# The first quarter of x loaded in two halves by two queues, ahead of ScalarE's weight parts

## What was changed

The load of the first quarter of x is split by partitions: SyncE issues partitions 0 to 63, ScalarE's queue partitions 64 to 127, each as its first transfer. ScalarE's two weight parts are issued behind its half. The centring product of that quarter waits for both halves on one semaphore. SyncE's other transfers keep their order.

```diff
--- before.py
+++ after.py
@@ -286,8 +286,9 @@
                 c = slice(h * TPH, (h + 1) * TPH)
                 sp.dma_start(xt[:, c, :], x_tok[:, c, :]).then_inc(xt_in[h], 16)
 
-            for q in range(2):
-                sp.dma_start(quarter(xf, q), quarter(x_feat, q)).then_inc(xf_in[q], 16)
+
+            sp.dma_start(quarter(xf, 0)[0:P // 2, :], quarter(x_feat, 0)[0:P // 2, :]).then_inc(xf_in[0], 16)
+            sp.dma_start(quarter(xf, 1), quarter(x_feat, 1)).then_inc(xf_in[1], 16)
             load_part(0, 1)
             load_part(1, 1)
             load_weights_of_choices(0)
@@ -544,6 +545,7 @@
                                      scale=SCALE * SCALE).then_inc(sum_scaled, 1)
 
 
+            act.dma_start(quarter(xf, 0)[P // 2:P, :], quarter(x_feat, 0)[P // 2:P, :]).then_inc(xf_in[0], 16)
             for e in range(2):
                 act.dma_start(we[:, e, 0:CH * P], w_experts[:, e, 0:CH * P]).then_inc(we_part_in[e][0], 16)
             nc.scalar.activation(table[:, :], nc.const_aps.tensor(0.0, (P, 1), f32), ACT.Silu)
@@ -845,7 +847,7 @@
 
             def centre_x(q):
                 pe.wait_ge(centre_ready, 1)
-                pe.wait_ge(xf_in[q], 16)
+                pe.wait_ge(xf_in[q], 32 if q == 0 else 16)
                 nc.tensor.matmul(centred_bank(q)[:, 0:Q], centre[:, :], quarter(xf, q),
                                  start=True, stop=True).then_inc(centred, 1)
```

## The computation

```python
def experts(x, weights, ensembles, proj_in, proj_out):
    h = relu(einsum('edi,bsi->bsed', proj_in, x))
    o = einsum('eid,bsed->bsei', proj_out, h)
    gate = einsum('bks,bkse->bse', weights, one_hot(ensembles, 8))
    return einsum('bsei,bse->bsi', o, gate)

def ffn(x, wg, wu, wd):              # integer weights times 1/127
    return (silu(x @ wg.T) * (x @ wu.T)) @ wd.T

# x: (16, 64, 128), weights and ensembles: (16, 64, 64)
x = x + experts(layernorm(x), ctx, ids, proj_in, proj_out)
x = x + ffn(layernorm(x), w_gate, w_up, w_down)
```

## The kernel as it stood

| | |
|---|---|
| median of 3 runs | 74.57 us (74.39 to 74.83) |
| the profiled execution, its time | 74.89 us |
| its span in the trace | 73.1 us |
| TensorE matmul busy | 68.8 us (94%) |
| VectorE busy | 61.6 us (84%) |
| GpSimd busy | 52.7 us (72%) |
| ScalarE busy | 50.7 us (69%) |
| chain that ended last | PE 75%, DVE 8%, DMA 6%, ACT 3% |
| loads of 128 KB of x, issue to landing | 3.1 us (median of 2) |
| ScalarE's weight parts, issue to landing | 3.2 us (median of 2) |
| loads of 256 KB of cw, issue to landing | 5.6 us (median of 2) |

### One profiled run, no edit

The page is one execution under the profiler, slowest core; times in us unless marked ns, Lnnn a source line. Parts: engine busy times, 40 slices in busy tenths (PEclk is TensorE's granted clock), DMA queues, the critical chain, the costliest instruction groups (busy, mean ns, idle before and its releaser), DMA issues.

```text
span 73.1 us, 1255 instructions
## 1 busy us (share of the span) xinstructions
PE 68.8 (94%) x359; PEld 55.8 (76%) x359; DVE 61.6 (84%) x141; ACT 50.7 (69%) x108; POOL 52.7 (72%) x59
## 2 busy tenths in 40 slices
PE   5999998999979999999999999999999999999950
PEld 2158875888748787767888888888889999999940
DVE  0035999999999999999987999999998799959770
ACT  1728875997987976799893554698774277889700
POOL 5136669726999749899986293899999578958710
PEclk9999999999999999999999999999999999999998
DMA  0999999970000000000012000000000000002024
GB/s 4 256 309 262 290 387 396 401 288 26 0 0 0 0 0 13 4 0 0 1 40 103 0 0 0 0 0 13 0 0 0 0 0 0 0 0 77 4 72 144
DMA packets 3614, 5.65 MB, mean 77 GB/s; under 512 B 404, under 2 KB 1688, under 8 KB 3608
## 3 DMA queue, kind: packets, MB, share of 16 engines
q1 hardware_dynamic: 3320, 5.31, 21.2%
q10 hardware_dynamic: 288, 0.26, 1.1%
HBM read 5.05 MB, written 0.53 MB: 76 GB/s over the span
## 4 chain that ended last, share of the span: by engine, by line
PE 75%; DVE 8%; DMA 6%; ACT 3%; issue 2%; SPq 2%
PE hid L903 11%; PE hid L907 11%; PE hid L904 11%; PE outp L907 10%; PE outp L904 10%; PE outp L903 10%; DMA cw<-ctx_kt 6%; PE gate_ps L899 5%; DVE hl L714 4%; ACT hh L527 2%; DVE chl_ps L695 2%; PE tr_ps L867 1%; DVE chl L689 1%; SPq L283 1%; SPq L290 1%
## 5 line engine op out<-in xcount | busy, mean ns | idle before, releaser
L527 ACT ACTIVATE hh<-hid 128x512 fp32r<-128x512 f32 x31 | 18.3, 597 | 7.0 <-PE hid L907 6.0
L714 DVE SCALAR_TENSOR_TENSOR hl<-hid,hh 128x512 fp32r<-128x512 f32 x31 | 20.8, 680 | 0.9 <-ACT hh L527 0.8
L384 POOL TENSOR_TENSOR acc<-acc,gated 128x512 f32<-128x512 f32 (+1 forms) x14 | 17.3, 1237 | 5.1 <-DVE gated L725 4.9
L903 PE MATMUL hid<-nh,weh 128*128 128x512 f32 x29 | 12.1, 417 | 0.5 <-DVE hl L714 0.5
L907 PE MATMUL outp<-hl,weh 128*128 128x512 f32 (+1 forms) x32 | 12.3, 384 | 0.0
L904 PE MATMUL outp<-hh,wel 128*128 128x512 f32 (+1 forms) x32 | 12.3, 384 | 0.0
L903 PE MATMUL outp<-hh,weh 128*128 128x512 f32 (+1 forms) x32 | 12.3, 383 | 0.0
L907 PE MATMUL hid<-nl,weh 128*128 128x512 f32 x29 | 11.5, 395 | 0.0
L904 PE MATMUL hid<-nh,wel 128*128 128x512 f32 x29 | 11.3, 391 | 0.0
L521 ACT ACTIVATE gbc<-gate_ps 128x512 f32<-128x512 f32 x16 | 9.5, 591 | 1.4 <-PE gate_ps L899 1.4
L707 DVE SCALAR_TENSOR_TENSOR msk<-ids,chl_ps 128x512 fp32r<-128x512 int32 x15 | 10.0, 675 | 0.0
(11 more groups left out here) (119 smaller groups left out, 152.8 us busy)
## 6 DMA issues: line engine op xcount, KB each, us to landing
we<-w_experts SPq DMA_DIRECT2D x6, 256.0 KB, 7.0
wf<-w_ffn SPq DMA_DIRECT2D x1, 576.0 KB, 7.8
cw<-ctx_kt SPq DMA_DIRECT2D x2, 256.0 KB, 5.6
ids<-ids_kt SPq DMA_DIRECT2D x2, 256.0 KB, 7.0
xt<-x_tok SPq DMA_DIRECT2D x2, 256.0 KB, 7.5
out_feat<-res SPq DMA_DIRECT2D x4, 128.0 KB, 1.7
we<-w_experts ACTq DMA_DIRECT2D x2, 128.0 KB, 3.2
xf<-x_feat SPq DMA_DIRECT2D x2, 128.0 KB, 3.1
```

The costliest lines, as they stand in the source:

```text
L384: nc.gpsimd.tensor_tensor(a, before, gated[:, n % 2, c], ALU.add).then_inc(acc_done, 1)
L527: nc.scalar.activation(hh[:, m % HR, :], hid_bank(m)[:, :], ACT.Relu).then_inc(hh_ready, 1)
L714: nc.vector.scalar_tensor_tensor(out=hl[:, m % HR, :], in0=hid_bank(m)[:, :], scalar=0.0, in1=hh[:, m % HR, :].bitcast(f32), op0=ALU.max, ...
L903: nc.tensor.matmul(dst, wh, xh, start=start, stop=False)
```

## Measured

The edit cost 0.74% of the run time.

| | before | after |
|---|---|---|
| median | 74.56 us (20 runs, 74.09 to 74.94) | 75.07 us (20 runs, 74.75 to 77.05) |
| ratio to before | 1 | 1.0074, 95% interval 1.0055 to 1.0093 |
| profiled execution | 74.89 us | 75.20 us |
| its span | 73.1 us | 73.4 us |

The change made the kernel slower by 0.74%, some 0.5 us. The two profiled executions differ by only 0.31 us, as the one of before took 0.33 us more than its median. So the traces show where the loss is, and the medians say how large it is. All ratios leave executions out that ran over 1.5% above the fastest of their kernel.

What follows compares the result with a forecast made beforehand. The prediction took the load of cw, behind x and four weight parts, as the bound. The 0.14 us gain ends in VectorE's wait for cw, so the sum is 0.0: 74.5 us, range 74.1 to 75.0 us.

Steps and rivals of the forecast that it cites:

- The first quarter of x arrives sooner, and at most 0.14 us can be used.: TensorE's first centring product, at 3.62 us, gains at most 0.14 us, as warm-up matmuls run to 3.48 us.
- The first weight part is later by one issue, about 0.4 us, and still ahead of its reader.: ScalarE's queue: cast from 3.68 to about 4.1 us, GpSimd's low part to about 4.5 to 5.2 us, reader at 5.45 us.
- the margin that the prediction saw: GpSimd's low part of the first weight part done at about 5.2 us, ahead of its reader at 5.45 us.
- None of this lies on the path.: The sooner quarters of x and the later first weight part leave the chain of waits through cw unchanged: 0.0 us.
- The same bytes go out, so cw lands where it did.: The load of cw: 1,024 KB up to its end, still issued fifth by SyncE, engines nearly saturated (0.97 share), landing unchanged.
- the strongest way to the other side: Weight part later than one issue, 64-partition transfers run less well: cw 0.45 us later, 75.0 us; slower by over 0.5%: 0.15.

Runs made afterwards that it cites:

- its two controls: Kernel before, not waiting for expert 1's first part: 74.64 us; kernel before, waiting for neither expert 1's two parts nor cw's first half: 74.42 us.

## Afterwards

### Why the prediction was wrong

The prediction was 74.5 us with a range of 74.1 to 75.0 us, no change in measure, with 0.15 for slower by over 0.5%. The kernel took 75.07 us against 74.56 us, a ratio of 1.0074 (1.0055 to 1.0093).

**The main cause.** The main cause is the issue of half of x put ahead of ScalarE's two weight parts, the first parts of experts 0 and 1. The second of them is the one on the changed kernel's chain of waits: it is issued at 2.20 us instead of about 1.15 us and lands at 6.64 us. ScalarE casts it at 6.66 instead of 5.63 us, 0.74 us of which it waits for this load, GpSimd makes the low part from that, and TensorE begins the third block (the first of expert 1) at 7.93 instead of 7.04 us. With a 2 KB transfer put between the two weight parts in the kernel before, which delays the issue of this part and leaves the issues of x, `cw` and expert 0's part as they were, the kernel took 75.12 us, a ratio of 1.0063 (1.0034 to 1.0092): nearly the whole loss. `cw` was used 0.30 us later in that trace too, but VectorE's first gated sum (the first expert's output times its gate, where both paths meet) waited 0.20 us for the path over expert 1's part and not for the one over `cw`. With the same transfer ahead of both parts it took 75.12 us as well (1.0074, 1.0033 to 1.0114).

Two other ways fall. ScalarE's table load began 1.04 us later (2.68 against 1.64 us), but ScalarE then still stood 0.50 us before its first cast. The centring product of the second quarter of x took 1.06 instead of 0.67 us; it took 0.98 and 1.05 us in two variants with x loaded whole and ScalarE's queue as before, which ran in 74.64 and 74.70 us.

**The first quarter of x arrives sooner, and at most 0.14 us can be used.** Right in its mechanism for this pair of traces: the centring product began at 3.45 instead of 3.62 us, 0.17 us sooner, right at the end of the warm-up matmuls (3.48 us), which caps the gain. The cap was read off one trace in which x came early: in two traces of kernels with the transfers of before the product waited for x and began at 3.90 and 3.88 us.

**The first weight part is later by one issue, about 0.4 us, and still ahead of its reader.** Mis-sized. The cast went from 3.68 to 4.42 us, by 0.74 us. The low part was ready at 5.53 us, and its reader moved from 5.45 to 5.59 us, so the margin that the prediction saw was used up, and of the 0.17 us won with x nothing was left at that product. The step took one issue at 0.4 us; the issue of the half of x took 0.57 us, and the one behind it 0.83 us, where the two issues of this queue had taken 0.40 and 0.46 us. By itself the step cost little: TensorE's first use of that low part moved by 0.14 us.

**"None of this lies on the path."** This is the step that failed. The prediction followed only the first of the two weight parts of ScalarE's queue, and put the delay of the second at nothing, without a reason. The diff itself names both, and the second has a reader of its own: ScalarE, which casts it ahead of everything that it does for the hidden blocks. Its slack was near 1 us (landed 3.5 us after an issue at about 1.15 us, cast at 5.63 us). The delay was near 2 us.

**The same bytes go out, so cw lands where it did.** Wrong: `cw` was issued at 2.89 instead of 2.57 us, and VectorE had it at 7.37 instead of 7.02 us, and at 7.69 us in a variant with the same transfers. Nor did the DMA engines stay nearly saturated: they moved 187 GB/s from 4 to 5 us instead of 316. Why `cw` was late is open, as neither of the two makes it late alone. With `cw` issued 0.57 us later by SyncE, behind 2 KB, the engines moved 201 GB/s from 4 to 5 us, and still `cw` came at 7.04 us and the kernel took 74.70 us (ratio 1.0009, 0.9979 to 1.0039). With both halves of x on SyncE's queue and `cw` issued at 3.52 us they moved 209 GB/s, and `cw` came at 6.79 us. The prediction had named a late `cw` as the strongest way to the other side, 0.45 us late for 75.0 us. The time came out near that (75.07 us) and `cw` was 0.35 us late, but in the changed kernel's trace VectorE was ready for its first gated sum only 0.09 us later than before, and waited 0.19 us more for the path over expert 1's part. The Trainium skill, DMA: Bandwidth & Descriptors, section "Issuing engines are not separate DMA queues", says that "Initiating DMAs on multiple engines concurrently will only save the time on the sequencer it takes to initiate the DMA". By that rule a second queue saves x no more than the time of an issue, and the trace agrees: the first product began 0.17 us sooner, and an issue of x had taken 0.38 to 0.42 us. The page calls that time usually small beside the transfer; here it was 0.57 us beside the 2.6 us from issue to landing, and the queue behind it paid it.

**One freed wait does not give the time back.** With the changed kernel no longer waiting for expert 1's first part, it still took 75.19 us (ratio 1.0043, 1.0009 to 1.0077): ScalarE then waited 0.70 us for expert 1's second part and VectorE 0.86 us for `cw`. With neither of expert 1's parts nor `cw` waited for, it took 74.66 us, 0.24 us above the kernel before with the same waits removed (74.42 us); the two are 0.51 us apart with the waits in place. So several loads are late at once and each hides the next. How the 0.51 us divide between expert 1's part, `cw`, expert 0's part and the later loads of SyncE's queue (expert 4's ended the chain once the earlier waits were gone) stays open: delaying the one part also made `cw` 0.30 us late, and no run made `cw` land late by itself.

### What to carry to other kernels

A transfer put at the head of a queue delays every transfer behind it; follow each of them to its reader and set the new landing against the time at which that reader was free, not only the first. An issue on an idle queue is not free: here it cost 0.5 to 0.6 us even for 2 KB, more than the split load won. When several loads are close to their readers, removing one wait shows only the next, so delay one transfer alone in the kernel before rather than only freeing one in the changed kernel, and read from the trace whether its landing moved and not only its issue, and which other landings moved with it.

### What the runs showed of the hardware

A transfer over 64 partitions took longer to issue than one over 128: 0.52 to 0.58 us for 64 rows of 1 KB or of 32 bytes, on ScalarE's queue and on SyncE's, against 0.38 to 0.46 us for the 128 rows of 1 KB at the head of the queues of the kernel before. The issue right behind such a transfer was long too, 0.56 us on SyncE's and 0.83 us on ScalarE's queue in the changed kernel.

Later issue and later landing are not the same. A part issued some 0.55 us later on ScalarE's queue, with SyncE's transfers by then ahead of it, landed some 1.8 us later (6.46 us, against about 4.65 us before, which is the issue at about 1.15 us and 3.5 us to the landing); `cw`, issued 0.57 us later on SyncE's queue, was used 0.02 us later. In every trace with a 64-partition transfer among the first ones, the GB/s of some window of 1 us between 3 and 6 us fell to 248 or lower (151 in the lowest), while no such window of the kernel before or its two controls was under 281. Such a fall did not always cost time: with the 2 KB transfer ahead of `cw` a window fell to 201 GB/s, and the kernel took 74.70 us. Why it comes is not settled: no run varied the partitions of a transfer with its place held.
